# A graph layer on one Trainium2 core: sums by node issued behind the second edge layer of the next block

## The chip, the core and the metric

The kernel runs on one core of a Trainium2 chip. The engines are TensorE (PE in the profile, its weight loads PEld), VectorE (DVE), ScalarE (ACT), GpSimd (POOL) and SyncE (SP, which only issues transfers). Each has an instruction stream of its own, and they meet through semaphores. The metric is the device time of one execution in microseconds (us); lower is better.

## What is computed

The layer takes 2500 nodes with 256 features, 82500 edges with 256 features and the edges' source and destination nodes, sorted by destination. Cut to what matters:

```
h    = max(layernorm(x), 0)
e    = relu(edge_attr @ We1 + be1) @ We2 + be2          # 256 -> 512 -> 256, per edge
msg  = relu(h[src] + e)
agg  = segment_sum(msg, dst, 2500)                      # sums by node
out  = x + relu(((1 + eps) * h + agg) @ Wn1 + bn1) @ Wn2 + bn2
```

Everything is float32. The edge network is nearly all of the arithmetic.

## The kernel before

**Tiling.** Edges are taken in blocks of 512, 162 blocks in all (`BLOCKS`); the last one is short. Products are made at float32 precision from three products of rounded parts: each operand is split into a rounded part (`hi`) and its remainder (`lo`), and each product is hi x hi + hi x lo + lo x hi. That is why PE has three lines for one product: 430 to 432 in the first layer, 445 to 447 in the second.

**The steps of one block**, by the helpers that issue them:

- `TR` (DVE, line 699) transposes the loaded edge features into `eT`; `E_HI` (ACT, 558) rounds them, `E_LO` (DVE, 707) makes the remainder and counts `elo_done`.
- `M1` (PE, 430 to 432) is the first layer: four groups of six matmuls of 512 columns, into three banks `psH`. It waits for `elo_done` on line 420, whose register work shows as line 426 or 424 in front of a group.
- `HIDDEN` (ACT, 567 and 571) applies bias and relu twice, once rounded; `HID_LO` (DVE, 724, four instructions) makes the remainder. `hid` has two buffers, so the third chunk on ACT waits for the first `HID_LO`.
- `M2` (PE, 445 to 447) is the second layer: 48 matmuls of 256 columns into `psM`.
- `MSG` (DVE, 732 twice and 743 twice, with ACT's 578 between them) adds the gathered rows `hg`, applies relu and cuts the message into three bfloat16 pieces, `msg`. `mlo_done` tells of the last piece. POOL gathers `hg` (368) after it has seen `pre_done`.
- `SEL` (DVE, 774) writes a 0/1 matrix `sel` of 32 columns that tells which edge belongs to which of the 32 nodes of a window. `AGG` (PE, 458, 16 short bfloat16 matmuls in four column strips) multiplies it with the pieces and so sums the messages by node into the single bank `psA`. Ahead of it PE's sequencer loads a number from `win_row` into a register (line 464): how many further windows the block touches.
- `ADD` (DVE, 778 and 787 twice) adds `psA` to the table `acc` and counts `added`.
- `AGGX` (PE, 478 to 483) and `ADDX` (DVE, 794 to 812) do the same for further windows. They stand under an `If` on that register. No instruction of either body ran in the profiled execution, but the test itself runs in each block: a compare and branch on line 478 (PE) and 794 (DVE), and a register addition on 484 and 812.

**The order.** It is written out by hand as loops over pairs of blocks, 79 rounds on PE (`Fori` on 501), 78 on DVE (927). In the pass for block b, PE issues `M1(b)`, `AGG(b-2)`, `M2(b-1)`, `AGGX(b-2)`. DVE (`iteration`, 901 to 910) issues `TR(b+1)`, the two register loads of `windows(b-2)` (760 and 761), `HID_LO(b)`, `ADD(b-2)`, `E_LO(b+1)`, `SEL(b-1)`, `MSG(b-1)`, `ADDX(b-2)`. Each engine runs its list strictly in this order. Waits are semaphore waits that stand in the helpers; the ones that matter here:

```
M1(b):    elo_done >= b+1;  chunk 3 also hfull_done >= 4b+1
AGG(b):   mlo_done >= 2b+2, sel_done >= b+1, added >= b
ADD(b):   agg_done >= b+1
SEL(b):   agg_done >= b-1
E_LO(b):  ehi_done >= b+1 (E_HI is ACT's step behind HIDDEN)
MSG(b):   m2_done, gathered, then mhi_done from ACT
```

After the loop come the last blocks, and then the node network with the same helpers (lines 519 to 526 and 967 to 988), which takes about the last 65 us. SP loads edges two blocks ahead, each time after `tr_done`.

Of the kernel before, what the change touches and what calls it, by code (L numbers as in the profile page):

```python
# [75 lines left out]
def gnn_program(nc, x, src, dst, edge, We1, be1, We2, be2, Wn1, bn1, Wn2, bn2, eps, out):  # L76
    assert SKIP * SL == JL * P - LEFT and WIN % J == 0 and BLOCKS % 2 == 0 and JL <= 2 and BLOCKS > P and EB == 4 * P
    ctx = ExitStack()
    with ctx:
# [325 lines left out]
        def _(pe):  # L405
# [11 lines left out]
            def M1(b, par, kind, first=False, sets=J):  # L417
                hi, lo = w1[kind]
                n = sets * P
                pe.wait_ge(elo_done, b + 1)  # L420
                for m in range(KH):

                    if m == 3:
                        pe.wait_ge(hfull_done, 4 * b + 1)
                    elif not first:
                        pe.wait_ge(hfull_done, 4 * b if m == 0 else 4 * b - 3 + m)
                    ps = psH[H_BANK[m]][:, 0:n]
                    c = slice(m * P, (m + 1) * P)
                    for k in range(KF):
                        nc.tensor.matmul(ps, hi[:, k, c], eT_hi[par][:, k, 0:n], start=(k == 0), stop=False)  # L430
                        nc.tensor.matmul(ps, hi[:, k, c], eT_lo[par][:, k, 0:n], start=False, stop=False)  # L431
                        last = nc.tensor.matmul(ps, lo[:, k, c], eT_hi[par][:, k, 0:n],  # L432
                                                start=False, stop=(k == KF - 1))
                    last.then_inc(m1_done, 1)

            def M2(b, par, kind, first=False, sets=J):
                hi, lo = w2[kind]
                pe.wait_ge(hlo_done, 4 * b + 4)
                for j in range(sets):
                    if j % 2 == 0 and not first:  # L440
                        pe.wait_ge(pre_done, 2 * b - 1 + j // 2)
                    ps = psM[j // 2][:, j % 2, :]
                    c = slice(j * P, (j + 1) * P)
                    for k in range(KH):
                        nc.tensor.matmul(ps, hid_hi[par][:, k, c], hi[:, k, :], start=(k == 0), stop=False)  # L445
                        nc.tensor.matmul(ps, hid_hi[par][:, k, c], lo[:, k, :], start=False, stop=False)  # L446
                        last = nc.tensor.matmul(ps, hid_lo[par][:, k, c], hi[:, k, :],  # L447
                                                start=False, stop=(k == KH - 1))
                    last.then_inc(m2_done, 1 if j + 1 < sets else 1 + J - sets)
# [4 lines left out]
            def sum_window(par, s, sets):  # L454

                for j in range(sets):
                    for t in range(P // Q):
                        last = nc.tensor.matmul(psA[t * Q:(t + 1) * Q, :, :], s[:, j, :],  # L458
                                                msg_top[par][:, j, :, t * FQ:(t + 1) * FQ],
                                                start=(j == 0), stop=(j == sets - 1), tile_position=(0, t * Q))  # L460
                return last

            def AGG(b, par, first=False, sets=J):
                more = pe.value_load(win_row[0:1, bass.ds(4 * b + 1, 1)], min_val=0, max_val=NW - 1)
                before = pe.snap(extra, min_val=0, max_val=BLOCKS * NW)
                pe.wait_ge(mlo_done, 2 * b + 2)
                pe.wait_ge(sel_done, b + 1)

                if not first:
                    pe.wait_ge(added, b)  # L470
                    pe.wait_ge(addedx, before + 1)
                sum_window(par, sel[par], sets).then_inc(agg_done, 1)
                return before, more
# [27 lines left out]
            with pe.Fori(0, LOOP) as i:  # L501
                for u in range(2):
                    b = 2 * i + 3 + u
                    M1(b, 1 - u, "e")
                    state = AGG(b - 2, 1 - u)
                    M2(b - 1, u, "e")
                    AGGX(b - 2, 1 - u, state)
            b = BLOCKS - 1
            M1(b, 1, "e", sets=JL)
# [9 lines left out]
            for g in range(GROUPS + 1):  # L519
                b = BLOCKS + g  # L520
# [145 lines left out]
        def _(dve):  # L666
# [36 lines left out]
            def E_LO(b, par, first=False):  # L703
                dve.wait_ge(ehi_done, b + 1)
                if not first:
                    dve.wait_ge(m1_done, 4 * b - 4)
                nc.vector.tensor_tensor(eT_lo[par][:, :, :], eT[:, :, :], eT_hi[par][:, :, :].bitcast(F32),  # L707
                                        ALU.subtract).then_inc(elo_done, 1)
# [9 lines left out]
            def HID_LO(b, par, first=False, chunks=range(KH), sets=J):  # L718
                for m in chunks:
                    dve.wait_ge(hfull_done, 4 * b + m + 1)  # L720
                    if m == 0 and not first:
                        dve.wait_ge(m2_done, 4 * b - 4)
                    n = sets * P
                    nc.vector.tensor_tensor(hid_lo[par][:, m, 0:n], hid[:, m % 2, 0:n],  # L724
                                            hid_hi[par][:, m, 0:n].bitcast(F32), ALU.subtract).then_inc(hlo_done, 1)

            def MSG(b, half, par):
                for q in range(2):
                    dve.wait_ge(m2_done, 4 * b + 2 * q + 2)
                    if q == 0:  # L730
                        dve.wait_ge(gathered[par], 16 * J * half + 16 * J)
                    nc.vector.tensor_tensor(pre[q][:, :, :], psM[q][:, :, :], hg[par][:, 2 * q:2 * q + 2, :],  # L732
                                            ALU.add).then_inc(pre_done, 1)
                dve.wait_ge(mhi_done, 2 * b + 2)
                MSG_REST(b, par, J)
# [30 lines left out]
            def window_at(w_first, k, last=NW - 1):  # L766

                dve.reg_add(further, w_first, k)
                return dve.snap(further, min_val=0, max_val=last)
# [6 lines left out]
            def sum_pieces():  # L776

                return nc.vector.tensor_reduce(summed[:, :], psA[:, :, :].rearrange("p c f -> p f c"), AX.X, ALU.add)

            def ADD(b, w):  # L780
                w_first, _ = w
                w_next = window_at(w_first, 1, NW)
                dve.wait_ge(agg_done, b + 1)
                sum_pieces().then_inc(sum_done, 1)
                dve.wait_ge(sum_done, b + 1)
                for w, mask in ((w_first, in_first), (w_next, in_next)):
                    last = nc.vector.scalar_tensor_tensor(window(w), summed[:, :], mask[:, bass.ds(b, 1)], window(w),
                                                          ALU.mult, ALU.add)
                last.then_inc(added, 1)

            def ADDX(b, w):

                w_first, more = w
                with dve.If(more > 0):
                    before = dve.snap(extra, min_val=0, max_val=BLOCKS * NW)

                    def select(k):

                        nc.vector.scalar_tensor_tensor(sel_x[:, :, :], ids, first_id[:, bass.ds(k, 1)], wanted(b),
                                                       ALU.add, ALU.is_equal).then_inc(selx_done, 1)  # L800

                    select(1)
                    with dve.Fori(1, more + 1) as k:
                        dve.wait_ge(aggx_done, before + k)
                        sum_pieces().then_inc(sumx_done, 1)
                        dve.wait_ge(sumx_done, before + k)
                        w = window_at(w_first, k)
                        nc.vector.tensor_tensor(window(w), summed[:, :], window(w), ALU.add).then_inc(addedx, 1)
                        with dve.If(more > k):

                            select(k + 1)
                dve.reg_add(extra, extra, more)
# [88 lines left out]
            def iteration(b, half, u):  # L901

                TR(b + 1, half + u, 1 - u)
                w = windows(b - 2)
                HID_LO(b, u)
                ADD(b - 2, w)
                E_LO(b + 1, 1 - u)
                SEL(b - 1, 1 - u)
                MSG(b - 1, half - 1 + u, 1 - u)
                ADDX(b - 2, w)  # L910

            TR(3, 1, 1)
            HID_LO(2, 0, chunks=(0, 1))
# [4 lines left out]
            w = windows(0)  # L918
# [8 lines left out]
            with dve.Fori(0, LOOP - 1) as i:  # L927
                for u in range(2):
                    iteration(2 * i + 4 + u, i + 2, u)
            b = BLOCKS - 1  # L930
            iteration(b - 1, b // 2, 0)

            w = windows(b - 2)
# [24 lines left out]
            w = windows(b)  # L958
# [8 lines left out]
            for g in range(GROUPS + 1):  # L967
                b = BLOCKS + g
# [43 lines left out]
```

## Time and profile before

| | us |
|---|---|
| median of 3 runs | 2052.66 (2051.59 to 2053.08) |
| the profiled execution, its own time | 2054.36 |
| its span in the profile | 2052.5 |
| PE busy | 2001.4 (98%) |
| DVE busy | 1636.1 (80%) |
| ACT busy | 1220.3 (59%) |
| POOL busy | 849.3 (41%) |
| PE's share of the chain that ended last | 95% |

The busy time of PE counts overlapping matmuls once, and the ends of matmuls are modelled. So the distance from one start to the next says more than the duration: a first-layer matmul has a duration of 0.40 us in the timeline, but the next one starts 0.235 us after it.
### The profile page before, as it was taken

To read this page: it belongs to the slowest core of one execution; us is meant where nothing else is said; L and a number is where in the kernel's file an instruction comes from. 1 tells how busy PE (TensorE), PEld (TensorE's weight loads), DVE (VectorE), ACT (ScalarE), POOL (GpSimd) and SP (SyncE) were. 2 spreads that over 40 slices of the span, in tenths; PEclk is the share of its full clock that TensorE was granted. 3 is DMA by queue.
4 is the path that set the end of the run, shared out by engine and by line. 5 is a ranking of instruction groups with operands and counts; after the bars stand their busy time and mean duration, and the time that the engine had idled before them with its cause. 6 is when DMAs were issued, how large, how long until landed. Compare 5 with 4: busy or idle time off the path is not lost.

```text
span 2052.5 us, 45934 instructions
## 1 busy us (share of the span) xinstructions
PE 2001.4 (98%) x14584; PEld 1742.2 (85%) x14585; DVE 1636.1 (80%) x2412; ACT 1220.3 (59%) x1847; POOL 849.3 (41%) x828
## 2 busy tenths in 40 slices
PE   4899999999999999999999999999999999999969
PEld 4788888888888888888888888888888888888858
DVE  8887888888788788878878878888887887888775
ACT  4665665665666566566566656656656665665643
POOL 4544443444444444344344444434444444443410
PEclk9999999999999999999999999999999999999989
DMA  7455554444444444434444444444444444444222
GB/s 172 114 107 100 97 103 88 82 91 93 82 87 94 85 84 92 89 82 88 96 82 87 94 85 84 91 90 82 88 96 82 86 93 87 84 91 91 64 62 80
DMA packets 396737, 186.03 MB, mean 91 GB/s; under 512 B 363684, under 2 KB 375024, under 8 KB 396722
## 3 DMA queue, kind: packets, MB, share of 16 engines
q1 hardware_dynamic: 362962, 99.03, 26.6%
q0 software_dynamic: 31104, 84.98, 17.3%
q10 hardware_dynamic: 2656, 1.84, 0.4%
q8 instruction: 8, 0.13, 0.0%
q14 instruction: 7, 0.06, 0.0%
HBM read 177.95 MB, written 5.19 MB: 89 GB/s over the span
## 4 chain that ended last, share of the span: by engine, by line
PE 95%; DVE 2%; DMA 1%; SPq 1%; issue 1%; ACT 0%; POOL 0%; ACTq 0%; DVEq 0%; POOLq 0%
PE psM L445 17%; PE psM L446 15%; PE psM L447 15%; PE psH L430 15%; PE psH L432 15%; PE psH L431 15%; PE psA L458 4%; DVE xh L862 1%; DMA xh<-in_x_dram 0%; SPq L275 0%; DMA h_rows<-h_sb 0%; DVE acc L943 0%; DMA hg<-h_rows,idx_now 0%; SPq L268 0%; POOL hg L368 0%
## 5 line engine op out<-in xcount | busy, mean ns | idle before, releaser
L368 POOL DMA_INDIRECT hg<-h_rows,idx_now x648 | 796.9, 1230 | 281.5 <-issue 153.9
L445 PE MATMUL psM<-w2e_hi,hid_hi 128*128 128x256 f32 x2580 | 741.3, 287 | 2.6 <-DVE pre L732 2.6
L447 PE MATMUL psM<-w2e_hi,hid_lo 128*128 128x256 f32 x2580 | 724.5, 281 | 0.0
L446 PE MATMUL psM<-w2e_lo,hid_hi 128*128 128x256 f32 x2580 | 724.4, 281 | 0.0
L430 PE MATMUL psH<-eT_hi,w1e_hi 128*128 128x512 f32 x1296 | 516.2, 398 | 17.0 <-DVE eT_lo L707 13.9
L571 ACT ACTIVATE hid<-psH,b1e 128x512 f32<-128x512 f32 x648 | 442.7, 683 | 149.2 <-DVE hid_lo L724 149.2
L578 ACT ACTIVATE msg<-pre 128x512 f32<-128x512 f32 x322 | 203.4, 632 | 548.9 <-DVE pre L732 548.9
L724 DVE TENSOR_TENSOR hid_lo<-hid,hid_hi 128x512 fp32r<-128x512 f32 x664 | 439.5, 682 | 106.5 <-ACT hid L571 105.9
L431 PE MATMUL psH<-eT_lo,w1e_hi 128*128 128x512 f32 x1296 | 514.3, 397 | 0.0
L432 PE MATMUL psH<-eT_hi,w1e_lo 128*128 128x512 f32 x1296 | 513.8, 396 | 0.0
L445 PEld LDWEIGHTS psM<-w2e_hi,hid_hi 128*128 128x128 f32 x2580 | 487.0, 189 | 29.6 <-issue 29.5
L743 DVE TENSOR_TENSOR msg<-msg 128x1024 f32<-128x1024 f32 x324 | 395.4, 1220 | 141.1 <-ACT msg L578 123.6
L446 PEld LDWEIGHTS psM<-w2e_lo,hid_hi 128*128 128x128 f32 x2580 | 487.4, 189 | 0.0
L447 PEld LDWEIGHTS psM<-w2e_hi,hid_lo 128*128 128x128 f32 x2580 | 486.5, 189 | 0.0
L567 ACT ACTIVATE hid_hi<-psH,b1e 128x512 fp32r<-128x512 f32 x648 | 444.2, 685 | 58.1 <-PE psH L432 5.6
L362 POOL COPY idx_now<-src_col 128x4 int32 (+1 forms) x162 | 30.1, 186 | 812.5 <-DVE pre L732 802.7
L732 DVE TENSOR_TENSOR pre<-psM,hg 128x512 f32<-128x512 f32 x322 | 220.7, 686 | 108.5 <-PE psM L447 106.7
L430 PEld LDWEIGHTS psH<-eT_hi,w1e_hi 128*128 128x128 f32 x1296 | 245.3, 189 | 70.9 <-DVE eT_lo L707 13.8
L432 PEld LDWEIGHTS psH<-eT_hi,w1e_lo 128*128 128x128 f32 x1296 | 245.4, 189 | 60.1
L431 PEld LDWEIGHTS psH<-eT_lo,w1e_hi 128*128 128x128 f32 x1296 | 245.7, 190 | 52.0
L707 DVE TENSOR_TENSOR eT_lo<-eT,eT_hi 128x1024 fp32r<-128x1024 f32 x167 | 203.3, 1217 | 5.8 <-ACT eT_hi L558 5.8
L699 DVE STREAM_TRANSPOSE eT<-e_in 128x1024 f32<-128x1024 f32 x162 | 200.5, 1238 | 0.8 <-DMA e_in<-in_edge_attr_dram 0.8
(97 smaller groups left out, 838.2 us busy)
## 6 DMA issues: line engine op xcount, KB each, us to landing
e_in<-in_edge_attr_dram SPq DMA_DIRECT2D x644, 128.0 KB, 4.1
hg<-h_rows,idx_now POOLq DMA_INDIRECT x648
h_rows<-h_sb SPq DMA_DIRECT2D x5, 512.0 KB, 2.9
h_sb<-xh SPq DMA_DIRECT2D x16, 160.0 KB, 4.8
out_dram<-pre SPq DMA_DIRECT2D x9, 256.0 KB, 2.1
xh<-in_x_dram SPq DMA_DIRECT2D x4, 512.0 KB, 7.4
hg<-in_x_dram SPq DMA_DIRECT2D x4, 512.0 KB, 4.2
hg<-in_L_gnn_We_dram ACTq DMA_DIRECT2D x4, 128.0 KB, 2.7
```

Source lines behind the costliest of these rows:

```text
L368: pool.indirect_dma_start(out=hg[par][:, j, :], out_offset=None, in_=htab, in_offset=bass.IndirectOffsetOnAxis(ap=idx_now[par][:, j:j + 1] ...
L430: nc.tensor.matmul(ps, hi[:, k, c], eT_hi[par][:, k, 0:n], start=(k == 0), stop=False)
L431: nc.tensor.matmul(ps, hi[:, k, c], eT_lo[par][:, k, 0:n], start=False, stop=False)
L432: last = nc.tensor.matmul(ps, lo[:, k, c], eT_hi[par][:, k, 0:n], start=False, stop=(k == KF - 1))
L445: nc.tensor.matmul(ps, hid_hi[par][:, k, c], hi[:, k, :], start=(k == 0), stop=False)
L446: nc.tensor.matmul(ps, hid_hi[par][:, k, c], lo[:, k, :], start=False, stop=False)
L447: last = nc.tensor.matmul(ps, hid_lo[par][:, k, c], hi[:, k, :], start=False, stop=(k == KH - 1))
L567: nc.scalar.activation(hid_hi[par][:, m, 0:n], psH[H_BANK[m]][:, 0:n], ACT.Relu, bias=b1[kind][:, m:m + 1])
L571: nc.scalar.activation(hid[:, m % 2, 0:n], psH[H_BANK[m]][:, 0:n], ACT.Relu, bias=b1[kind][:, m:m + 1]).then_inc(hfull_done, 1)
L724: nc.vector.tensor_tensor(hid_lo[par][:, m, 0:n], hid[:, m % 2, 0:n], hid_hi[par][:, m, 0:n].bitcast(F32), ALU.subtract).then_inc(hlo_done, 1)
L732: nc.vector.tensor_tensor(pre[q][:, :, :], psM[q][:, :, :], hg[par][:, 2 * q:2 * q + 2, :], ALU.add).then_inc(pre_done, 1)
L743: nc.vector.tensor_tensor(m[:, 0:sets, c + 1, :], m[:, 0:sets, c, :], top[:, 0:sets, c, :], ALU.subtract).then_inc(done, 2)
```

## The change

Two lists are written in another order; no instruction is added or removed in the program, except that some waits fold together.

```diff
@@ tensor engine, loop over pairs of blocks @@
                     M1(b, 1 - u, "e")
+                    M2(b - 1, u, "e")
                     state = AGG(b - 2, 1 - u)
-                    M2(b - 1, u, "e")
                     AGGX(b - 2, 1 - u, state)
@@ vector engine, iteration(b, half, u) @@
                 HID_LO(b, u)
+                E_LO(b + 1, 1 - u)
+                MSG(b - 1, half - 1 + u, 1 - u)
                 ADD(b - 2, w)
-                E_LO(b + 1, 1 - u)
+                ADDX(b - 2, w)
                 SEL(b - 1, 1 - u)
-                MSG(b - 1, half - 1 + u, 1 - u)
-                ADDX(b - 2, w)
```

On PE, in a pass of the loop, the sums stood between the layers. In the rows below psH is the first layer's bank, psA the sums' and psM the second layer's; before:

```order
L432 MATMUL psH<-eT_hi,w1e_lo 128x512
L464 ISA
L464 TENSOR_LOAD win_row
L464 ISA x2
L465 ISA
L467 REGISTER_ALU [waits mlo_done]
L471 REGISTER_ALU [waits added,sel_done]
L458 MATMUL psA<-msg,sel 32x192 [waits addedx]
L458 MATMUL psA<-msg,sel 32x192 x15
L438 ISA
L441 ISA [waits hlo_done]
L445 MATMUL psM<-w2e_hi,hid_hi 128x256 [waits pre_done]
```

On PE in the same pass of the changed kernel, from the last matmul of the second layer to the test for further windows:

```order
L447 MATMUL psM<-w2e_hi,hid_lo 128x256
L464 ISA
L464 TENSOR_LOAD win_row
L464 ISA x2
L465 ISA
L471 REGISTER_ALU [waits added,sel_done,mlo_done]
L458 MATMUL psA<-msg,sel 32x192 [waits addedx]
L458 MATMUL psA<-msg,sel 32x192 x15
L478 COMPARE_AND_BRANCH
```

The test and the register work of the next first layer (L484, L426) used to follow 48 long matmuls; now they follow the 16 short ones.

On DVE, from the remainders of the hidden layer to the test on L794, before:

```order
L724 TENSOR_TENSOR hid_lo<-hid,hid_hi 128x512 [waits hfull_done] x3
L768 ISA
L778 TENSOR_REDUCE summed<-psA 128x64 [waits agg_done]
L787 ISA [waits sum_done]
L787 SCALAR_TENSOR_TENSOR acc<-summed,in_first,acc 128x64
L787 ISA
L787 SCALAR_TENSOR_TENSOR acc<-summed,in_next,acc 128x64
L707 TENSOR_TENSOR eT_lo<-eT,eT_hi 128x1024 [waits m1_done,ehi_done]
L774 TENSOR_TENSOR sel<-node_id,val_col 128x128 [waits agg_done]
L732 TENSOR_TENSOR pre<-psM,hg 128x512 [waits gathered0,m2_done]
```

and on DVE in the changed kernel, the same stretch:

```order
L724 TENSOR_TENSOR hid_lo<-hid,hid_hi 128x512 [waits hfull_done] x3
L707 TENSOR_TENSOR eT_lo<-eT,eT_hi 128x1024 [waits m1_done,ehi_done]
L732 TENSOR_TENSOR pre<-psM,hg 128x512 [waits gathered0,m2_done]
L732 TENSOR_TENSOR pre<-psM,hg 128x512 [waits m2_done]
L743 TENSOR_TENSOR msg<-msg 128x4x256 [waits mhi_done]
L743 TENSOR_TENSOR msg<-msg 128x4x256 [waits mmid_done]
L768 ISA
L778 TENSOR_REDUCE summed<-psA 128x64 [waits agg_done]
L787 ISA [waits sum_done]
L787 SCALAR_TENSOR_TENSOR acc<-summed,in_first,acc 128x64
```

The addition and the selection moved behind the message, so that the end of a DVE pass is short additions, the test, the selection and, in every second block, the jump back of the loop.

## Rows read from the trace of the kernel before

**Rows 1.** The page's part 4: the chain that ended last, by engine.

```profile
PE 95%; DVE 2%; DMA 1%; SPq 1%; issue 1%; ACT 0%; POOL 0%; ACTq 0%; DVEq 0%; POOLq 0%
```

**Rows 2.** Timeline of one block, PE and PEld: start, us, engine, line, operation, [idle before].

```profile
1003.11 0.40 PE L430 MATMUL psH<-eT_hi,w1e_hi 128*128 128x512 f32 x1
...
1008.50 0.39 PE L432 MATMUL psH<-eT_hi,w1e_lo 128*128 128x512 f32 x1
1008.81 0.53 PE L458 MATMUL psA<-msg,sel 128*32 128x192 bf16 x16
1009.27 0.38 PE L445 MATMUL psM<-w2e_hi,hid_hi 128*128 128x256 f32 x1
1009.50 0.28 PE L446 MATMUL psM<-w2e_lo,hid_hi 128*128 128x256 f32 x1
...
1014.96 0.28 PE L447 MATMUL psM<-w2e_hi,hid_lo 128*128 128x256 f32 x1
1015.08 0.40 PE L430 MATMUL psH<-eT_hi,w1e_hi 128*128 128x512 f32 x1
```

**Rows 3.** Waits: who waited for whom, us in total, times, longest.

```profile
PE psA L458 <- DVE acc L787: 2.4, 1, 2.4
PE psA L458 <- DVE msg L743: 2.2, 1, 2.2
```

**Rows 4.** PE timeline at the loop's entry, where the sums follow a second layer.

```profile
70.91 0.53 PE L458 MATMUL psA<-msg,sel 128*32 128x192 bf16 x16
71.80 0.49 PE L430 MATMUL psH<-eT_hi,w1e_hi 128*128 128x512 f32 x1 [0.36 <-issue]
```

**Rows 5.** PE's sequencer by line: count, ns min/median/max, first and last start.

```profile
L478 PEldq COMPARE_BRANCH  x162: 208/208/379, 70.9 to 1980.9; - x162
L478 PEldq COMPARE_BRANCH  x1: 208/208/208, 1013.0 to 1013.0; - x1
L478 PEldq COMPARE_BRANCH  x1: 338/338/338, 1978.0 to 1978.0; - x1
L501 PEldq COMPARE_BRANCH  x79: 72/203/207, 94.1 to 1956.6; - x79
```

**Rows 6.** DVE timeline of the same block: start, us, line, operation, [idle before].

```profile
1003.32 0.69 DVE L732 TENSOR_TENSOR pre<-psM,hg 128x512 f32<-128x512 f32 x1 [0.56 <-PE psM L447]
1004.77 2.56 DVE L743 TENSOR_TENSOR msg<-msg 128x1024 f32<-128x1024 f32 x2 [0.77 <-ACT msg L578]
1007.25 1.24 DVE L699 STREAM_TRANSPOSE eT<-e_in 128x1024 f32<-128x1024 f32 x1
1008.41 1.25 DVE L724 TENSOR_TENSOR hid_lo<-hid,hid_hi 128x512 fp32r<-128x512 f32 x2
...
1011.58 0.35 DVE L778 TENSOR_REDUCE summed<-psA 128x64 f32<-128x192 f32 x1
...
1012.30 0.28 DVE L787 SCALAR_TENSOR_TENSOR acc<-summed,in_next,acc 128x64 f32 x1
1012.50 1.22 DVE L707 TENSOR_TENSOR eT_lo<-eT,eT_hi 128x1024 fp32r<-128x1024 f32 x1
1013.63 0.28 DVE L774 TENSOR_TENSOR sel<-node_id,val_col 128x128 bf16<-128x128 f32 x1
```

**Rows 7.** ACT timeline of the same block, its step behind HIDDEN.

```profile
1010.82 1.05 ACT L558 CAST eT_hi<-eT 128x1024 fp32r<-128x1024 f32 x1
```

**Rows 8.** DVE's sequencer by line, around the ends of two passes.

```profile
L794 DVEq COMPARE_BRANCH  x1: 56/56/56, 1018.1 to 1018.1; - x1
L760 DVEq FUSED_REGOPS  x2: 82/136/190, 1018.8 to 1019.2; - x2
L722 DVEq ALU_OP  x1: 40/40/40, 1020.4 to 1020.4; - x1
L794 DVEq COMPARE_BRANCH  x1: 56/56/56, 1006.1 to 1006.1; - x1
L760 DVEq ALU_OP  x1: 40/40/40, 1006.5 to 1006.5; - x1
```

## The prediction, made before the changed kernel ran

> **What bounds the kernel now.** I read the page's part 4 first: 95% of the chain that ended last is PE [rows 1], which the table above has busy for 98% of the span. So the question is what PE does in a pass, and whether anything makes it pause. The timeline of one block answers that [rows 2]. From M1's first matmul (1003.11) to the next M1's first (1015.08) are 11.97 us. M1's 24 matmuls take 5.39 us from first to last start (1003.11 to 1008.50), so 0.234 us each and 5.63 for all. M2's stand 0.119 apart: 5.46 us for the 46 steps from 1009.50 to 1014.96, so 5.7 us for 48. Together 11.3 us, and the remaining 0.65 us is what the sums cost between the layers: 0.08 us until the 16 short matmuls start, 0.46 us until M2's first (1008.81 to 1009.27), and 0.11 us because that first matmul's weight load is not hidden (0.23 us to the next start instead of 0.12). No part of it is a wait for another engine. In the list of waits, line 458 waited twice in the whole execution, 4.6 us together [rows 3]. PE is thus full in the loop, and between M2 and the next M1 there is no gap at all (1014.96 to 1015.08).
>
> That seam is free although the test for further windows, a register addition and the next M1's own register work stand in it. The sequencer does them early: the compare and branch of line 478 started at 1013.0 [rows 5], while M2's last matmul started at 1014.96 [rows 2]. The sequencer was some 17 matmuls, about 2 us, ahead. The same holds for the register load in front of the sums, which in this order has M1's long matmuls to hide it.
>
> **What the change can save.** The sums now have all of M2 more for their inputs, 5.7 us. But the trace shows only the 4.6 us of waits above, at the ends of the loop, and the code behind the loop keeps its old order. I count no gain. The mode change of the array (16 short matmuls in strips between long ones) still happens once a block, so its 0.65 us stays: the short ones have to start behind a long stream and a long one behind them, whichever layer it belongs to.
>
> **What it costs on PE.** Behind the sums there now stand, before the next M1: the test (478), the addition (484), in every second block the loop's own compare and branch (501) with a register instruction, and M1's register work (426). The cover for that is no longer 48 matmuls of 0.119 us but the 16 short ones, 0.46 us from their start to where the next matmul could start. Could the sequencer be further ahead? The short matmuls enter its queue as any others, 16 of them fill what it was seen to run ahead by (17), so it leaves them at about the time the first of them starts. The trace has one place with exactly this order: the loop's entry, where M2(1) is followed by AGG(0), the test and M1(3). There the sums start at 70.91 and M1's first matmul at 71.80, with 0.36 us of idle time put down to issue [rows 4]. That is 0.89 us instead of 0.46, so **0.43 us of pause**. Line 478's branch took 379 ns there, the longest of all 162; in the passes where it stood behind M2 it took 208, and behind the sums of block 160 (1978.0) it took 338 [rows 5]. At the entry two register instructions of loop set-up also stand in the chain, about 0.1 us each by the steps between neighbours there (estimate). Without them an inner block pays 0.43 - 0.21 = 0.22 us. A block at the loop's end pays in their place the branch of 501, 203 ns [rows 5] and the register instruction and the steps around both, about 0.37 us (estimate from the same steps): 0.43 - 0.21 + 0.37 = 0.59 us. The mean is 0.40. If the branch takes 338 instead of 379 ns, it is 0.36; if it takes the usual 208, it is 0.23. I take **0.36 us a block**, since the two places with the branch right behind 16 sums show 338 and 379; the ends are 0.22 and 0.43. Over the loop's 158 blocks: 57 us, with ends 35 and 68.
>
> The Trainium skill, "Advanced Engine Details and Errata", Control Flow Timing, puts a compare-and-branch at about 108 ns. By that figure the branch would be 0.23 us shorter than the 338 of [rows 5], the pause 0.13 us and the sum 21 us; the trace disagrees (208 at least on line 478), and the row decides.
>
> **What it costs on DVE.** DVE has a chain of its own through a pass, and so far it has room: it idles 0.56 us for M2's result in this block [rows 6]. The new order, added up from the first HID_LO (H):
> - H to E_LO: E_LO now needs only ACT's 558, which ends at 1010.82 + 1.05 = 1011.87 with H at 1008.41 [rows 6, 7]: 3.5 us. Before, ADD stood in front and E_LO began at 1012.50, 4.09 us.
> - E_LO to the first 732: 1.13 us (1012.50 to 1013.63); first to second 732, no longer waiting: 0.6 us, as two HID_LO of the same size (1.25 for two with an end of 0.69).
> - second 732 to the first 743: 1.45 us (1003.32 to 1004.77), 0.77 of it the wait for ACT; 743 twice: 2.48 us (to 1007.25).
> - ADD: 778 to the second 787: 0.72 us (1011.58 to 1012.30).
> - second 787 to H of the next block. Here the sequencer counts. The test (794) and what follows can no longer run under the 1.2 us of a 743; they run under a 787, where 0.20 us separates starts. From 794 to 760 took 0.4 us in one pass (1006.1 to 1006.5) and 0.7 us in one with the loop's jump (1018.1 to 1018.8) [rows 8]; SEL's own register step adds 0.14 (estimate). From 760, the two register loads and waits to line 722 take 1.6 us (1018.8 to 1020.4), and H follows 0.1 us later at most. Before, part of that ran ahead of TR; now 2.15 and 2.5 us pass from the second 787 to H.
>
> Sum: 3.5 + 1.13 + 0.6 + 1.45 + 2.48 + 0.72 = 9.88, and with 2.15 or 2.5 it is 12.03 and 12.38, on average **12.2 us** against 11.97 now. DVE's chain thus grows from about 11.4 (11.97 less its idle 0.56) past PE's old period, to within 0.1 us of PE's new one (11.97 + 0.36 = 12.33). The longer one sets the time; they overlap and do not add, because DVE's E_LO has over 1 us of slack to the M1 that needs it (it ends at 1012.50 + 1.22 = 1013.72, M1 starts at 1015.08), and that slack takes up the unevenness of the pairs.
>
> **The rest.** ACT does the same work and waits for DVE's HID_LO as before. POOL's gather starts behind MSG, which moves nearer to the end of M2, earlier if anything. SP's loads follow TR, which moves by under 1 us of two blocks' lead. At the loop's exit SEL(159) now stands behind MSG(159) and ADD(158), and AGG(159) waits for it right after a short M1: about 1.2 us once, by the 0.72 and the steps above (estimate). I add 1 us.
>
> **How the numbers follow.** The profiled execution took 2054.36 us; its span is 2052.5 and the median of the runs 2052.66, so I add to the median: 2052.7 + 57 + 1, less 2 us because the first blocks use up DVE's and PE's present slack, gives 2108 or 2109; I say **2108 us**. A measurement of this kernel tells 0.2% (4 us) from no change.
>
> **Rivals.**
> 1. PE's seam sets the time, as above: 2108, between 2086 and 2121. Chance 0.45.
> 2. DVE becomes the bound. For it: the sum above, 12.2 us, with steps at the ends known only to 0.1 us. If PE's branch stays short (0.22 us), DVE's 0.25 to 0.4 us a block (upper end: TR waits for another 0.15 us of register work) gives 40 to 63 us, so 2093 to 2116, middle 2101. Against it: it needs PE's pause to be smaller than I think. Chance 0.35.
> 3. Not slower. If PE's sequencer gets the sums out of its hands while M2 still runs, the test, the jump and M1's registers fit under M2 and the short matmuls, and if DVE also gets through TR earlier, the period stays at 11.97. It decides at 0.46 us: all that stands between the sums' first start and M1's first must fit in there. The time is then 2053 (2050 to 2057). For it: M1 and M2 are seen to cover 2 us. Against it: the entry needed 0.89 us, and the run-ahead of 17 is about the number of the short matmuls. Chance 0.10.
> 4. Both add up: E_LO comes late in each pass and PE, its queue empty, pays the seam on top: 0.25 + 0.36 = 0.6 us a block, 2148. Against it: the slack of over 1 us. Chance 0.10.
>
> Cases 1 and 2 hold 0.8, and their ends set the range: 2086 to 2121, widened for a 501 branch or a DVE step that is 0.07 us longer than read (11 us) to **2084 to 2132**. Faster by over 0.2%: 0.03, from the low end of case 3. Within 0.2%: 0.07. Slower: 0.90.
>
> **What would show it.** In the profile after, PE's L430 should have a new idle time put down to issue, some 158 times 0.2 to 0.6 us, and the first M1 start should lie about 0.7 to 1.0 us behind the start of 458. The branch of 478 should start right at the sums, with a median over 300 ns. If instead L430 idles for DVE's eT_lo (707), case 2 holds, and DVE's wait for psM (0.56 us in this block [rows 6]) is gone. If the spacing of M1 starts stays near 11.97, both are hidden. The prediction fails if the sums in their new place cost less than in the old one, for which I see no row.

## The result, and the profile after

The changed kernel takes **2141.6 us** (2140.56 to 2143.04 in 4 runs) against 2052.1, a ratio of 1.0436, 95% interval 1.0418 to 1.0454. It is slower, as forecast, but by 89 us and not by 56: the time lies 10 us above the range. The profiled execution has a span of 2138.7 us, 86 us more than before.

The chain that ended last, part 4 of the page of the changed kernel, answers to [rows 1], where PE had 95%:

```profile
DVE 27%; PE 25%; issue 23%; ACT 13%; DVEq 9%; DMA 1%; SPq 1%; ACTq 1%; POOL 0%; POOLq 0%
```

PE is no longer the bound. The chain now runs through DVE's steps, through ACT's steps that DVE waits for (13%), through register work of DVE's sequencer (DVEq, 9%) and through time to which the profile gives no releaser (issue, 23%; not all of it is register work, a piece of 1.01 us in each pass lies under line 743 itself). PE's 25% are mostly blocks in which the chain was followed along PE's matmuls from one M1 to the next. That does not make PE the bound there: through the whole loop, M1 starts 0.13 to 0.14 us behind the end of DVE's line 707.

The PE timeline of two neighbouring seams of the changed kernel answers to [rows 2] and [rows 4]:

```profile
1006.93 0.53 PE L458 MATMUL psA<-msg,sel 128*32 128x192 bf16 x16
1007.61 0.49 PE L430 MATMUL psH<-eT_hi,w1e_hi 128*128 128x512 f32 x1 [0.15 <-DVE eT_lo L707]
...
1019.03 0.53 PE L458 MATMUL psA<-msg,sel 128*32 128x192 bf16 x16
1020.45 0.49 PE L430 MATMUL psH<-eT_hi,w1e_hi 128*128 128x512 f32 x1 [0.89 <-DVE eT_lo L707]
```

From one M1 to the next are 12.84 us (1007.61 to 1020.45); the next start in the same timeline is at 1032.61, 12.16 us on. The mean is 12.50 against 11.94 over the loop before, and 158 blocks x 0.56 us is 88 us: the whole loss is in the loop's period. In both seams PE waits for line 707, DVE's edge remainders. That is rival 2, not case 1.

DVE's timeline of the changed kernel over the same block answers to [rows 6]:

```profile
1000.46 0.28 DVE L787 SCALAR_TENSOR_TENSOR acc<-summed,in_next,acc 128x64 f32 x1
1000.82 0.29 DVE L774 TENSOR_TENSOR sel<-node_id,val_col 128x128 bf16<-128x128 f32 x1
1001.02 1.24 DVE L699 STREAM_TRANSPOSE eT<-e_in 128x1024 f32<-128x1024 f32 x1
1002.61 1.29 DVE L724 TENSOR_TENSOR hid_lo<-hid,hid_hi 128x512 fp32r<-128x512 f32 x2 [0.34 <-issue]
...
1006.25 1.23 DVE L707 TENSOR_TENSOR eT_lo<-eT,eT_hi 128x1024 fp32r<-128x1024 f32 x1 [0.34 <-ACT eT_hi L558]
1007.39 1.28 DVE L732 TENSOR_TENSOR pre<-psM,hg 128x512 f32<-128x512 f32 x2
1009.44 2.56 DVE L743 TENSOR_TENSOR msg<-msg 128x1024 f32<-128x1024 f32 x2 [0.77 <-ACT msg L578]
1011.91 0.35 DVE L778 TENSOR_REDUCE summed<-psA 128x64 f32<-128x192 f32 x1
...
1012.63 0.28 DVE L787 SCALAR_TENSOR_TENSOR acc<-summed,in_next,acc 128x64 f32 x1
1013.01 0.29 DVE L774 TENSOR_TENSOR sel<-node_id,val_col 128x128 bf16<-128x128 f32 x1
1013.75 1.25 DVE L699 STREAM_TRANSPOSE eT<-e_in 128x1024 f32<-128x1024 f32 x1 [0.45 <-issue]
1015.43 1.29 DVE L724 TENSOR_TENSOR hid_lo<-hid,hid_hi 128x512 fp32r<-128x512 f32 x2 [0.43 <-issue]
```

No step of DVE waits for PE any more; the two 732 stand back to back. What DVE idles for is issue: 0.34 us between the transpose and the first hidden remainder in one pass, 0.45 and 0.43 us in the pass with the loop's jump. DVE is busy for only 78% of the span (1667.0 us) and still sets the pace, by a fixed chain of DVE, ACT and sequencer steps. The share of busy time says little here.

PE's and DVE's sequencers in the changed kernel, to be read beside [rows 5] and [rows 8], with the sums at the loop's entry as the first line, to be read beside [rows 4]:

```profile
70.60 0.53 PE L458 MATMUL psA<-msg,sel 128*32 128x192 bf16 x16
L478 PEldq COMPARE_BRANCH  x1: 371/371/371, 70.6 to 70.6; - x1
L478 PEldq COMPARE_BRANCH  x155: 208/208/371, 70.6 to 1994.1; - x155
L478 PEldq COMPARE_BRANCH  x1: 208/208/208, 1007.0 to 1007.0; - x1
L927 DVEq COMPARE_BRANCH  x1: 56/56/56, 1013.2 to 1013.2; - x1
L927 DVEq FUSED_REGOPS  x1: 63/63/63, 1013.5 to 1013.5; - x1
```

PE's branch stands where it was expected, right at the start of the sums (1007.0 against 1006.93), but takes its usual 208 ns, not 338. At the loop's entry it stands just as close behind the sums (70.6 against 70.60) and takes 371. DVE's jump takes 0.3 us from the branch to the next register instruction.

### The profile page after: what moved, and what is told of

Same layout as the page of the kernel before. It is cut to its first block, busy times and chain, and to the rows that moved or that the text cites. A ratio compares the mean times of both kernels' runs of the same rounds, so it can differ in the third digit from the quotient of the medians.

```text
span 2138.7 us, 46011 instructions
## 1 busy us (share of the span) xinstructions
PE 2011.2 (94%) x14584; PEld 1765.1 (83%) x14585; DVE 1667.0 (78%) x2412; ACT 1211.9 (57%) x1847; POOL 804.6 (38%) x828
## 4 chain that ended last, share of the span: by engine, by line
DVE 27%; PE 25%; issue 23%; ACT 13%; DVEq 9%; DMA 1%; SPq 1%; ACTq 1%; POOL 0%; POOLq 0%
DVE msg L743 8%; DVE pre L732 7%; ACT eT_hi L558 5%; PE psH L430 4%; PE psM L445 4%; PE psM L447 4%; PE psM L446 4%; ACT hid L571 4%; PE psH L431 4%; PE psH L432 4%; DVE hid_lo L724 4%; ACT msg L578 4%; DVEq L761 3%; DVEq L760 3%; DVE eT_lo L707 3%
## 5 line engine op out<-in xcount | busy, mean ns | idle before, releaser
L368 POOL DMA_INDIRECT hg<-h_rows,idx_now x648 | 751.4, 1160 | 281.5 <-issue 153.9
L445 PE MATMUL psM<-w2e_hi,hid_hi 128*128 128x256 f32 x2580 | 725.9, 281 | 5.5 <-DVE pre L732 5.5
L430 PE MATMUL psH<-eT_hi,w1e_hi 128*128 128x512 f32 x1296 | 529.8, 409 | 92.2 <-DVE eT_lo L707 81.0
L578 ACT ACTIVATE msg<-pre 128x512 f32<-128x512 f32 x322 | 198.0, 632 | 328.2 <-DVE pre L732 328.2
L732 DVE TENSOR_TENSOR pre<-psM,hg 128x512 f32<-128x512 f32 x322 | 206.2, 682 | 2.3 <-DMA hg<-h_rows,idx_now 2.3
```

The source lines that it names most:

```text
L368: pool.indirect_dma_start(out=hg[par][:, j, :], out_offset=None, in_=htab, in_offset=bass.IndirectOffsetOnAxis(ap=idx_now[par][:, j:j + 1] ...
```

## Experiments

**Theory D**: DVE's own chain through a pass sets the period (12.16 us, and 12.84 with the loop's jump), and inside it the register work that no long instruction covers any more. **Theory P**: PE's pause behind the sums sets it. The experiments undo one part, or take away one engine's sequencer work and leave the other's. The edits are cut to what matters and stand against the changed kernel, but for the last one.

### Each half of the change alone

VectorE's new order with TensorE's old one:

```diff
                     M1(b, 1 - u, "e")
-                    M2(b - 1, u, "e")
                     state = AGG(b - 2, 1 - u)
+                    M2(b - 1, u, "e")
                     AGGX(b - 2, 1 - u, state)
```

> VectorE's new order alone; TensorE keeps the sums between its layers. Theory D (VectorE's own chain through a pass sets the period of 12.50 us): nothing changes against the changed kernel, 2141 us, within 5. Theory P (TensorE's pause behind the sums sets it): TensorE's seams are those of before, so 2052 to 2058 us.

Measured: 2142.2 us, ratio to before 1.0437 (1.0420 to 1.0454), the changed kernel's own time. With PE's list in its old order, the sums between the layers, the whole loss is still there. Two neighbouring starts of M1 in its trace, 12.83 us apart:

```profile
1008.49 0.49 PE L430 MATMUL psH<-eT_hi,w1e_hi 128*128 128x512 f32 x1
...
1021.32 0.49 PE L430 MATMUL psH<-eT_hi,w1e_hi 128*128 128x512 f32 x1 [0.59 <-DVE eT_lo L707]
```

Theory P falls.

TensorE's new order with VectorE's old one:

```diff
                 HID_LO(b, u)
+                ADD(b - 2, w)
                 E_LO(b + 1, 1 - u)
+                SEL(b - 1, 1 - u)
                 MSG(b - 1, half - 1 + u, 1 - u)
-                ADD(b - 2, w)
                 ADDX(b - 2, w)
-                SEL(b - 1, 1 - u)
```

> TensorE's new order alone; VectorE keeps its addition ahead of the edge remainders (line 707). Both theories: the addition waits for the sums, which now come at the end of the pass, the remainders stand behind the addition, and the next first layer waits for them. From the start of the sums to the next first layer: 0.64 us for the sums, 0.9 us for the addition, 1.2 us for the remainders, some 0.25 us for the semaphores, so 3.0 us instead of 0.5 to 0.9. Period about 14.4 us, 2420 to 2460 us.

Measured: 2516.7 us, ratio 1.2267 (1.2243 to 1.2292). The wait is as expected and most periods are about 14.3 us, but the time is 57 us above the range. PE's timeline of two of its seams and of the first layer behind the second, without its rows of lines 431 and 432, so that three matmuls start from one row of line 430 to the next:

```profile
1022.44 0.53 PE L458 MATMUL psA<-msg,sel 128*32 128x192 bf16 x16
1025.30 0.49 PE L430 MATMUL psH<-eT_hi,w1e_hi 128*128 128x512 f32 x1 [2.33 <-DVE eT_lo L707]
...
1036.79 0.53 PE L458 MATMUL psA<-msg,sel 128*32 128x192 bf16 x16
1039.64 0.49 PE L430 MATMUL psH<-eT_hi,w1e_hi 128*128 128x512 f32 x1 [2.33 <-DVE eT_lo L707]
1040.44 0.40 PE L430 MATMUL psH<-eT_hi,w1e_hi 128*128 128x512 f32 x1
1041.39 0.63 PE L430 MATMUL psH<-eT_hi,w1e_hi 128*128 128x512 f32 x1
1042.67 0.63 PE L430 MATMUL psH<-eT_hi,w1e_hi 128*128 128x512 f32 x1
1043.95 0.53 PE L430 MATMUL psH<-eT_hi,w1e_hi 128*128 128x512 f32 x1
1044.79 0.40 PE L430 MATMUL psH<-eT_hi,w1e_hi 128*128 128x512 f32 x1
```

and the same kernel's stretches, with PE's granted clock behind the busy times:

```profile
1014.00:1029.00 15.00, 12.67 (x93) 11.07 (x92) 10.28 (x16) 7.82 (x14) 5.49 (x6) 1.00 0.39 70
1029.00:1045.00 16.00, 13.68 (x90) 11.78 (x89) 11.18 (x16) 7.45 (x13) 6.79 (x7) 0.89 0.31 74
```

PE idles 2.33 us in both seams. Behind some of these pauses the granted clock falls: 0.89 as the mean of the second stretch, a mixture of full speed (2.4 GHz) and the lower level (1.2 GHz). There three matmuls take 1.28 us instead of 0.70 (1041.39 to 1042.67), and such a block takes about 15.9 us. By the starts of M1 it is 56 blocks of 156, about 87 us more, which is what puts the time above the range. PE's move thus needs DVE's addition to move too, and DVE's new order alone costs the 89 us (first experiment).

### One engine's sequencer work taken away

The tests for further windows are left out below on one engine or both (their bodies never run on this data). TensorE without the test:

```diff
-                with pe.If(more > 0):
-                    with pe.Fori(1, more + 1) as w:
...
                 pe.reg_add(extra, extra, more)
```

> The changed kernel without TensorE's test for further windows and its body (the data has none, so the sums stay complete); the register load and addition stay. TensorE's sequencer has 0.2 to 0.27 us less between the sums and the next first layer. Theory D: unchanged, 2141 us, within 4. Theory P: 0.2 us less a block, 2105 to 2112 us.

Measured: 2142.5 us. No change, as theory D wants.

VectorE without the test:

```diff
-                with dve.If(more > 0):
...
                 dve.reg_add(extra, extra, more)
```

> The changed kernel without VectorE's test for further windows and its body (none in the data); the register addition stays. Theory D: 0.2 us less between the second addition and the selection in each block, so 32 us less: 2105 to 2112 us. Theory P: unchanged, 2141 us.

Measured: 2109.5 us, ratio 1.0277 (1.0260 to 1.0295). 32 us less, 0.2 us a block, for a branch that is recorded as 56 ns and the steps around it.

VectorE's loop written out for four blocks:

```diff
-            with dve.Fori(0, LOOP - 1) as i:
-                for u in range(2):
-                    iteration(2 * i + 4 + u, i + 2, u)
+            with dve.Fori(0, (LOOP - 1) // 2) as i:
+                for n in range(2):
+                    for u in range(2):
+                        iteration(4 * i + 4 + 2 * n + u, 2 * i + 2 + n, u)
```

> The changed kernel with VectorE's loop body written out for four blocks, so that the loop jumps back 39 times instead of 78. Theory D: a pass with the jump takes 12.84 us of period and one without 12.16, so 39 jumps fewer save 39 x 0.67 = 26 us: 2112 to 2119 us. If TensorE's pauses set the time: unchanged, 2141.

Measured: 2111.8 us (2109.8 to 2112.7), 29.8 less than the changed kernel's 2141.6, where 26 were expected. In its trace, a pass without the jump needs 2.13 to 2.18 us from the second 787 to the next first hidden remainder, and one with the jump 2.67 where the changed kernel has 2.80. So the 39 jumps taken away gave 0.65 us each, 25 us, and the other 5 us are the 0.13 us by which the 39 passes that still jump became shorter. Why they did was not tested.

VectorE's register loads moved to where it idles anyway, between the chunks of the hidden remainders:

```diff
-                w = windows(b - 2)
-                HID_LO(b, u)
+                HID_LO(b, u, chunks=(0, 1))
+                w_first = dve.value_load(...)
+                HID_LO(b, u, chunks=(2,))
+                more = dve.value_load(...)
...
+                HID_LO(b, u, chunks=(3,))
```

> The changed kernel with VectorE's two register loads from win_row moved from behind the transpose to between the chunks of the hidden remainders, where VectorE idles anyway. Theory D: the transpose is followed by the first remainder after 1.24 us instead of 1.63, which saves 0.39 us of 12.50; then TensorE's pauses (0.03 us in one block and 0.46 us in the next, so 12.19 us on average) take over: 2092 to 2100 us. Theory P: unchanged, 2141 us.

Measured: 2088.9 us, ratio 1.0177 (1.0160 to 1.0194), 3 us below the range. More than half of the loss, 53 us, is two register loads behind a 1.24 us transpose. And here the bound changes hands. PE's timeline of this kernel:

```profile
1009.23 0.53 PE L458 MATMUL psA<-msg,sel 128*32 128x192 bf16 x16
1009.72 0.49 PE L430 MATMUL psH<-eT_hi,w1e_hi 128*128 128x512 f32 x1
...
1021.21 0.53 PE L458 MATMUL psA<-msg,sel 128*32 128x192 bf16 x16
1022.07 0.49 PE L430 MATMUL psH<-eT_hi,w1e_hi 128*128 128x512 f32 x1 [0.34 <-issue]
```

PE no longer waits for line 707, which ends about 1 us before M1 starts; behind the sums it pauses for its own sequencer. From the start of the sums to M1 are 0.49 us in one block and 0.86 in the block with the jump, against 0.46 to the next matmul before [rows 2]. So case 1's pause exists, at 0.03 and 0.40 us, 0.22 on average: 34 us of the 37 that this kernel has over the one before. The expectation had 0.46 for the second; 0.06 us less in 79 blocks is 5 us, which puts the time below its range.

### From there back to the old time

Both loops written out for four blocks, with the loads between the chunks (the loops changed as above, on TensorE one pair of blocks ahead of the loop):

```diff
-            with pe.Fori(0, LOOP) as i:
-                for u in range(2):
+            with pe.Fori(0, (LOOP - 1) // 2) as i:
+                for v in range(4):
```

> The register loads between the chunks of the hidden remainders (as in the run before, 2089 us) and both loops, TensorE's and VectorE's, written out for four blocks. There TensorE's pauses set the time: 0.03 us in a block without and 0.41 us in a block with the jump of its loop. Half the jumps are gone: 39 x 0.38 = 15 us less, 2070 to 2077 us. If VectorE still bound that version: its jumps would give 26 us, 2063.

Measured: 2072.2 us, ratio 1.0102 (1.0085 to 1.0118).

No tests on either engine, with the loads between the chunks (the two edits on the tests shown above, together):

```diff
-                with pe.If(more > 0):
...
-                with dve.If(more > 0):
...
```

> The register loads between the chunks of the hidden remainders (2089 us), and neither engine tests for further windows (none in the data). TensorE's sequencer then has 0.27 us less behind the sums: nothing of the 0.03 us pause in one block and 0.14 us of the 0.41 in the other is left, 24 us less: 2062 to 2068 us. If VectorE bound that version: 32 us less, 2057.

Measured: 2066.0 us, ratio 1.0070 (1.0053 to 1.0087). This run and the one before it came out at the values for PE as the bound.

Everything together: the two sets of edits above in one kernel.

```diff
-                with pe.If(more > 0):
-                with dve.If(more > 0):
-            with pe.Fori(0, LOOP) as i:
+            with pe.Fori(0, (LOOP - 1) // 2) as i:
-            with dve.Fori(0, LOOP - 1) as i:
+            with dve.Fori(0, (LOOP - 1) // 2) as i:
...
```

> The changed order with all of the sequencers' extra work thinned out together: register loads between the chunks of the hidden remainders, no tests for further windows on either engine (none in the data), and both loops written out for four blocks. If the new place of the sums costs nothing but what the sequencers do behind them, only 39 jumps of TensorE's loop with 0.14 us each are left: 2054 to 2060 us. If the place itself cost something (the 16 short matmuls between second and first layer): 0.07 us a block or more, from 2065 us on.

Measured: 2059.2 us, ratio 1.0035 (1.0021 to 1.0049). 4 to 10 us over the kernel before are left, of which 39 jumps explain 5: in its trace three of four M1 start 0.46 us behind the sums and one, behind the jump, 0.60. So the new place of the sums costs next to nothing by itself. What costs is that the sequencers' work behind the short instructions has no cover.

A place with cover on both sides: TensorE's sums behind the first 24 matmuls of the second layer, VectorE's order as before. This edit stands against the kernel before.

```diff
                 for j in range(sets):
+                    if j == 2 and middle is not None:
+                        middle()
...
-                    state = AGG(b - 2, 1 - u)
-                    M2(b - 1, u, "e")
+                    M2(b - 1, u, "e", middle=lambda: state.append(AGG(b - 2, 1 - u)))
...
```

> The kernel before with TensorE's sums issued in the middle of the second layer, behind its first 24 matmuls; VectorE's order as before. The sums get 2.8 us more for their inputs and still have 24 long matmuls behind them, so TensorE has no pause there. VectorE's addition waits until they are done, about 9.5 us after the start of the first layer instead of 8.5, and the edge remainders end at about 11.7, just ahead of the next first layer's weight load at 11.9. Same time as before, 2050 to 2057 us; if the remainders come late, up to 0.1 us a block more, 2070.

Measured: 2051.2 us, ratio 0.9995 (0.9985 to 1.0004). It gives the sums' inputs half of M2 more and costs nothing. It also gains nothing, since no one waited for these inputs. No version ran that is faster than the kernel before.

## Why the prediction missed, step by step

- **PE is the bound before, with no wait in the loop, and the change has nothing to save.** Right: the sums in the middle of M2, with more time for their inputs, take the same time.
- **DVE's chain, the term that was mis-sized.** Forecast 12.03 and 12.38 us; measured 12.16 and 12.84. Three parts:
  - The part from H to the second 787 was put at 9.88 us. It is 10.02 (1002.61 to 1012.63). All of the difference is in the first step: H to E_LO 3.64 and not 3.5 us. I took the end of ACT's 558 as the start of 707, and left out the 0.12 us that lie between them in the new trace.
  - The end of an ordinary pass, put at 2.15 us, is 2.15 (1000.46 to 1002.61). In part that is luck: from the test on line 794 to line 760 it is 0.61 us where the steps named add up to 0.54, and from there to line 722 it is 1.51 and not 1.6.
  - The end of a pass with the jump, put at 2.5 us, is 2.80 (1012.63 to 1015.43). From the test to line 760 (1012.6 to 1013.8) the steps named add up to 0.84 us and took 1.17. In the old order 0.1 us lay between the branch of line 927 and the next register instruction (1018.4 and 1018.5 in its trace), now 0.3, and one more register instruction stands ahead of it. Why the branch takes longer there was not tried.
- **Which of the two sets the time.** This is the step that failed. I gave PE 12.33 us and DVE 12.2 and took the larger; they are 12.16 (where PE is the bound, at 2088.9 us) and 12.50. PE was put too high because I took the branch's 338 and 379 ns [rows 5] for what it takes behind the sums. Both are of places outside the loop. In the changed kernel the branch starts just as close behind the sums in the loop as at the entry, with 12 of the 16 sums still to start in both; in the loop it takes 208 ns and at the entry 371. So neither the order nor what PE has queued makes it long; what does at those two places stays open. With 208 ns, my own working had 0.23 us of pause, and 0.22 was found.
- **The range.** Case 2 was the right mechanism, but its own range, 2093 to 2116, ends 25 us too low: it allowed DVE 0.25 to 0.4 us a block, and 0.56 was measured. The upper end of the whole range, 2132, came from PE's case and a small allowance. That the time is slower, as forecast, is thus right for another reason than the one I gave most weight.
- **They overlap and do not add.** Right: 2142 with PE's old order and 2142.5 with less work on PE's seam (first and third experiment above), and 2089, not less, once DVE's part is shortened. Case 4, that both add up, had the nearest number (2148), but these runs exclude it.
- **Rival 3** does not hold. It needed everything between the sums' start and M1's to fit into 0.46 us, and where PE is the bound that takes 0.49 and 0.86; DVE's chain alone also made the kernel slower. The Trainium skill ("TensorE: Matmul & The Clock Gate", on engine queue depths) gives TensorE a queue of 64. Line 478's branch started at 1007.0, with the sums (1006.93), so the sequencer was not ahead of them; the trace goes with the run-ahead of 17 matmuls and not with a longer one.
- **ACT, POOL, SP and the exit of the loop** play no visible part: none of their waits grew into PE's or DVE's chain but ACT's, which was in DVE's sum, and the loop's period explains 88 of the 89 us.

## What to carry to other kernels

In this kernel branches, register loads and waits on registers cost nothing under a long instruction of the same engine, and held up the next step where only short ones covered them. Before a step is moved, list what the sequencer does between it and the next long one and compare that with what the engine still has queued: here 16 short matmuls cover 0.46 us and a small addition 0.2. An engine with 20% of idle time can become the bound if the idle time is what covers its sequencer and its waits for others. A chain that is summed from the rows of a kernel in which it had slack can come out too short, here by 0.3 us of 12.5, so its range should be wider upward than downward. And a duration from outside a loop is to be checked against one from inside it before it is multiplied by the number of passes.

## What the runs showed that was not expected

- DVE's compare and branch is recorded with 56 ns but costs 0.2 us a block when nothing covers it (32 us over the loop), and a jump back of DVE's loop makes its pass 0.65 us longer (2.80 against 2.15 us at its end).
- The same branch of PE, equally close behind the start of the sums, takes 208 ns in the loop and 371 ns at the loop's entry.
- Pauses of 2.3 us of TensorE in passes of 14 us came with a granted clock that fell in part of the passes (0.954 as the mean of the run with TensorE's order alone), and blocks of 14.3 us became blocks of 15.9. With pauses of 0.15 and 0.89 us, in the changed kernel, it stayed at 0.99.
